# State-space scan and feed-forward kernel on eight cores: first transfers issued by ScalarE as well, TensorE waits for two weights, first inputs in one slot, transfers of SyncE in another order

## What was changed

ScalarE issues the load of the per-row constants at the start, and the loads of the output weights and the output bias once the first two weights have landed; those two get a signal of their own, which TensorE waits for in step 1 and GpSimd in the first feed-forward step. TensorE's wait for weights is for two loads and stands ahead of the first projection. ScalarE issues the write of tile 0's dx parts and the first load of dx rows, which waits for one of the two zeroing jobs and not both. SyncE loads A's rows after the first rows of delta. All first inputs are made in slot 15 of step -1 (they were in slots 4 to 12). In every step SyncE loads the next step's first delta rows ahead of the store of the output, and the second half of them ahead of the write of b. The constants of the feed-forward part are made at the end of step -2, one step earlier.

```diff
--- before.py
+++ after.py
@@ -69,7 +69,8 @@
     UC = P // UNITS
     NK = INNER // 2
     EPS = 1e-5
-    WEIGHT_LOADS = 4
+    WEIGHT_LOADS = 2
+    LOAD_FIRST_DX = 4
     LEAD, LAG = 3, 2
     RING = 5
     C_RING = 4
@@ -81,7 +82,7 @@
 
     EXP_T, SUM_U, LN_U, RECIP_U, TURN_DX_FIRST, TURN_DX = 0, 1, 2, 3, 4, 9
     DX_REST, DELTA_FIRST = 9, 8
-    FIRST_INPUTS = (4, 4, 5, 6, 8, 9, 11, 12)
+    FIRST_INPUTS = (15,15,15,15,15,15,15,15)
 
     Y_TURN, PLACE_C = 2, 4
     MIX, ADD_X = (13, 14), (13, 14, 15)
@@ -192,11 +193,11 @@
 
         (per_row_loaded, weights_loaded, ident_zeroed, ident_made, rows_zeroed, a_rows_zeroed, c_zeroed,
          setup_dve, setup_act, setup_done, a_split, a_written, a_loaded, ffn_setup, ffn_biased, diag_made,
-         ffn_ready) = (
+         ffn_ready, late_weights) = (
             sig(name, 0) for name in (
                 "per_row_loaded", "weights_loaded", "ident_zeroed", "ident_made", "rows_zeroed", "a_rows_zeroed",
                 "c_zeroed", "setup_dve", "setup_act", "setup_done", "a_split", "a_written", "a_loaded", "ffn_setup",
-                "ffn_biased", "diag_made", "ffn_ready"))
+                "ffn_biased", "diag_made", "ffn_ready", "late_weights"))
 
 
         exponent_filled = sig("exponent_filled", 16)
@@ -408,6 +409,25 @@
 
             return b_parts[:, a, :, :].rearrange("p h (b c) -> p (h b) c", c=NS)[:, 0:2 * H2:3, :]
 
+        def load_dx(queue, st, k):
+
+            if not is_chunk(2 * st.r + 2 + k):
+                return
+            queue.wait_ge(*st.of(dx_written, 1))
+            queue.wait_ge(*st.of(input_filled, 0, 8 * k + 8))
+            for g in range(G):
+                lo = (2 * g + k) * QT * P
+                queue.dma_start(dx_rows[32 * g:32 * g + TERMS, k, g, :, :].rearrange("p q c -> p (q c)"),
+                             all_parts_thrice(dx_dram[st.r + 1, :, lo:lo + QT * P])
+                             ).then_inc(rows_loaded[k].handle, 16)
+
+        def write_dx(queue, st):
+            queue.wait_ge(*st.of(dx_last, 2))
+            for g in range(G):
+                queue.dma_start(token_group(dx_dram[st.r + 2], g),
+                             dx_parts[g:P:G, :, :, :].rearrange("p h a c -> p (h a) c")
+                             ).then_inc(dx_written.handle, 16)
+
         Step.setup = setup_done
         block = ctx.enter_context(nc.Block())
 
@@ -415,11 +435,8 @@
         def _(sp):
 
             sp.dma_start(x_in[:, :], x[0:P, :]).then_inc(x_loaded.handle, 16)
-            sp.dma_start(per_row_sb[:, :], per_row).then_inc(per_row_loaded.handle, 16)
-            loads = [sp.dma_start(dst, src).then_inc(weights_loaded.handle, 16) for dst, src in (
-                (x_proj_sb[:, :], x_proj), (wdt_sb[:, :], dt_proj), (out_proj_sb[:, :], out_proj),
-                (bout_sb[:, :], bout.to_broadcast([P, D])))]
-            assert len(loads) == WEIGHT_LOADS
+            sp.dma_start(x_proj_sb[:, :], x_proj).then_inc(weights_loaded.handle, 16)
+            sp.dma_start(wdt_sb[:, :], dt_proj).then_inc(weights_loaded.handle, 16)
 
             def write_a():
 
@@ -460,19 +477,6 @@
                                  every_part_thrice(b_dram[st.r + 1, :, lo:lo + QT * P])
                                  ).then_inc(rows_loaded[k].handle, 16)
 
-            def load_dx(st, k):
-
-                if not is_chunk(2 * st.r + 2 + k):
-                    return
-                sp.wait_ge(*st.of(dx_written, 1))
-                sp.wait_ge(*st.of(input_filled, 0, 8 * k + 8))
-                for g in range(G):
-                    lo = (2 * g + k) * QT * P
-                    sp.dma_start(dx_rows[32 * g:32 * g + TERMS, k, g, :, :].rearrange("p q c -> p (q c)"),
-                                 all_parts_thrice(dx_dram[st.r + 1, :, lo:lo + QT * P])
-                                 ).then_inc(rows_loaded[k].handle, 16)
-
-
             def write_b(st):
                 sp.wait_ge(*st.of(b_last, 2))
                 for g in range(G):
@@ -488,13 +492,6 @@
                         delta_parts[:, :, :, k * TC:(k + 1) * TC].rearrange("p a h t -> p (a h) t")
                     ).then_inc(delta_written.handle, 16)
 
-            def write_dx(st):
-                sp.wait_ge(*st.of(dx_last, 2))
-                for g in range(G):
-                    sp.dma_start(token_group(dx_dram[st.r + 2], g),
-                                 dx_parts[g:P:G, :, :, :].rearrange("p h a c -> p (h a) c")
-                                 ).then_inc(dx_written.handle, 16)
-
             def load_x(tile):
                 sp.dma_start(x_in[:, :], x[tile * P:(tile + 1) * P, :]).then_inc(x_loaded.handle, 16)
 
@@ -508,21 +505,19 @@
                 next_x(Step(-3))
                 write_a()
                 write_b(Step(-2))
-                load_a()
                 next_x(Step(-2))
                 load_b(Step(-1), 0)
-                write_dx(Step(-2))
                 write_delta(Step(-2))
+                write_b(Step(-1))
+                sp.wait_ge(*Step(-1).of(delta_written, 1))
                 sp.wait_ge(rows_zeroed.handle, 2)
-                load_dx(Step(-1), 0)
-                sp.wait_ge(*Step(-1).of(delta_written, 1))
                 load_delta(Step(0), 0, 0)
-                write_b(Step(-1))
+                load_a()
                 load_b(Step(-1), 1)
-                load_dx(Step(-1), 1)
+                load_dx(sp, Step(-1), 1)
                 load_delta(Step(0), 0, 1)
                 next_x(Step(-1))
-                write_dx(Step(-1))
+                write_dx(sp, Step(-1))
                 write_delta(Step(-1))
                 write_b(Step(0))
 
@@ -532,26 +527,26 @@
                 if is_tile(r + LEAD + 1):
                     next_x(st)
                 load_b(st, 0)
-                load_dx(st, 0)
+                load_dx(sp, st, 0)
                 load_delta(st, 1, 1)
                 if is_tile(r - 1):
 
                     sp.wait_ge(*st.of(x1_steps, -2, 1))
                     sp.dma_start(x_res[:, :], x[(r - 1) * P:r * P, :]).then_inc(res_loaded.handle, 16)
                 load_b(st, 1)
-                load_dx(st, 1)
+                load_dx(sp, st, 1)
+                sp.wait_ge(*st.of(delta_written, 1))
+                load_delta(Step(r + 1), 0, 0)
                 if is_tile(r - 2):
 
                     sp.wait_ge(*st.of(out_made, -2))
                     sp.dma_start(out[(r - 2) * P:(r - 1) * P, :], y_out[:, :]).then_inc(out_stored.handle, 16)
-                sp.wait_ge(*st.of(delta_written, 1))
-                load_delta(Step(r + 1), 0, 0)
                 if is_tile(r + 2):
-                    write_dx(st)
+                    write_dx(sp, st)
                     write_delta(st)
+                load_delta(Step(r + 1), 0, 1)
                 if is_tile(r + LEAD):
                     write_b(Step(r + 1))
-                load_delta(Step(r + 1), 0, 1)
 
             first_steps()
             for i in range(TILES + LAG):
@@ -564,7 +559,6 @@
         def _(pe):
             mm = pe.matmul
             pe.wait_ge(setup_done.handle, 1)
-            pe.wait_ge(weights_loaded.handle, 16 * WEIGHT_LOADS)
 
             def exponent(st, k, s):
 
@@ -644,6 +638,8 @@
                 r = st.r
                 if r == 0:
                     pe.wait_ge(a_loaded.handle, 16 * G)
+                if r == 1:
+                    pe.wait_ge(late_weights.handle, 16 * WEIGHT_LOADS)
                 if r == LAG:
                     pe.wait_ge(ffn_ready.handle, 1)
                 for k in range(2):
@@ -682,6 +678,8 @@
                                   start=True, stop=True)
                     last.then_inc(x_turned.handle, 1)
                 if slot == PROJECT and is_tile(r + LEAD):
+                    if r == -LEAD:
+                        pe.wait_ge(weights_loaded.handle, 16 * WEIGHT_LOADS)
                     pe.wait_ge(*st.of(x_scaled, LEAD, H2))
                     pe.wait_ge(*st.of(dx_rest, LEAD - 1))
                     xn = xn_t[:, (r + LEAD) % 2, :, :]
@@ -753,10 +751,14 @@
         @block.scalar
         def _(act):
 
+            act.dma_start(per_row_sb[:, :], per_row).then_inc(per_row_loaded.handle, 16)
             act.preload_act_table_set("natural_log_exp_and_others")
             act.wait_ge(per_row_loaded.handle, 16)
             act.activation(a_exp[:, :, :], A_log_sb, ACT.Exp).then_inc(setup_act.handle, 1)
             act.wait_ge(setup_done.handle, 1)
+            act.wait_ge(weights_loaded.handle, 16 * WEIGHT_LOADS)
+            act.dma_start(out_proj_sb[:, :], out_proj).then_inc(late_weights.handle, 16)
+            act.dma_start(bout_sb[:, :], bout.to_broadcast([P, D])).then_inc(late_weights.handle, 16)
 
             def place_input(st, k, s, filled):
 
@@ -834,6 +836,11 @@
 
             def prepare(st, slot):
 
+                if first_of_all(st) and slot == PROJECT - 1:
+                    write_dx(act, st)
+                if st.r == -1 and slot == LOAD_FIRST_DX:
```

(6 more changed lines are left out.)

## The program it belongs to

```python
def forward(x):                                   # x: (32, 512, 256), sequences of 512 tokens
    xin = layernorm(x)
    xn = layernorm(xin) * ln_w + ln_b
    dtr, B, C = split(xn @ w_xproj, (64, 64, 64))
    delta = softplus(dtr @ w_dt + b_dt)           # 256 channels
    A = -exp(A_log)                               # 256 x 64 states
    for t in tokens:
        h = exp(delta[t] * A) * h + (delta[t] * xn[t]) * B[t]
        y[t] = sum_n(h * C[t])
    x = x + (y + xin * Dp) @ w_out
    s = layernorm(x) @ Win + bin                  # 64 units
    g = sum_inner(relu(s * W1 + b1) * W2) + b2    # 16 inner values for each unit
    return x + g @ Wout + bout
```

## Where the time went without the edit

| what | value |
|---|---|
| median of three runs | 772.71 us (772.52 to 772.96) |
| the profiled execution: its own time, its span on the slowest core | 773.09 us, 771.3 us |
| spans of the eight cores | 767.5 to 771.3 us |
| TensorE matmul busy | 656.5 us (85%) |
| VectorE busy | 694.9 us (90%) |
| ScalarE busy | 654.9 us (85%) |
| GpSimd busy | 557.3 us (72%) |
| stretch from 0 to 55.5 us: VectorE, ScalarE, TensorE busy | 27.49, 20.46, 19.71 us |
| stretch from 229 to 578 us (eight steps): VectorE, ScalarE, TensorE busy | 334.95, 324.43, 318.12 us |

### Its profile

One profiled execution on the slowest core, in us unless ns is written; L12 is line 12 of the kernel. 1 busy time (PEld: TensorE's weight loads), 2 busy tenths in 40 slices (PEclk: granted clock), 3 DMA queues, 4 the chain that ended last, 5 costly groups with the idle time before them and its releaser, 6 DMA issues.

```text
span 771.3 us, 16970 instructions; the slowest of 8 cores (767.5 to 771.3 us)
## 1 busy us (share of the span) xinstructions
PE 656.5 (85%) x6560; PEld 345.9 (45%) x6560; DVE 694.9 (90%) x599; ACT 654.9 (85%) x990; POOL 557.3 (72%) x306
## 2 busy tenths in 40 slices
PE   2255998899898989989899989989898989899895
PEld 2222544444454535445454544445454544444473
DVE  6449999999999999999899999999999998989981
ACT  3259798899989999899999999998999989798933
POOL 7619959797988979798788979798697959602100
PEclk9999999999999999999999999999999999999996
DMA  3332222222222221222222121222221122120000
GB/s 85 81 88 75 54 63 62 60 65 57 80 53 71 66 59 64 63 72 52 78 53 70 58 68 64 59 82 48 72 63 58 59 61 66 46 72 34 24 16 14
DMA packets 72146, 46.95 MB, mean 61 GB/s; under 512 B 56057, under 2 KB 62650, under 8 KB 71994
## 3 DMA queue, kind: packets, MB, share of 16 engines
q1 hardware_dynamic: 72066, 45.87, 21.6%
HBM read 34.11 MB, written 11.73 MB: 59 GB/s over the span
## 4 chain that ended last, share of the span: by engine, by line
PE 34%; ACT 21%; DVE 15%; issue 14%; SPq 6%; DMA 6%; POOL 3%; ACTq 0%; DVEq 0%
PE y_ps L638 13%; DVE state L965 13%; ACT decay L780 8%; PE input_ps L599 7%; PE exponent_ps L580 7%; ACT hidden L895 5%; DMA delta_rows<-delta_parts 3%; SPq L447 3%; ACT state L767 2%; SPq L479 2%; PE post_ps L719 1%; ACT c_cols L831 1%; ACT xn_t L854 1%; PE post_ps L743 1%; DMA dx_parts<-dx_parts_sb 1%
## 5 line engine op out<-in xcount | busy, mean ns | idle before, releaser
L965 DVE TENSOR_TENSOR_SCAN state<-decay,state 128x1040 f32<-128x1040 f32 x256 | 611.8, 2412 | 21.3 <-ACT decay L780 13.0
L767 ACT ACTIVATE state<-input_ps 128x1024 f32<-128x1024 f32 x248 | 276.8, 1116 | 48.1 <-PE input_ps L599 44.6
L638 PE MATMUL y_ps<-state,c_cols 128*32 128x128 f32 x3968 | 280.8, 411 | 18.5 <-DVE y_tok L981 10.2
L780 ACT ACTIVATE decay<-exponent_ps 128x1024 f32<-128x1024 f32 x252 | 262.1, 1040 | 6.8 <-PE exponent_ps L580 6.1
L580 PE MATMUL exponent_ps<-delta_rows,a_rows 128*128 128x256 bf16 x1008 | 154.1, 276 | 45.7 <-ACT decay L780 35.0
L638 PEld LDWEIGHTS y_ps<-state,c_cols 128*32 128x32 f32 x3968 | 124.8, 119 | 103.1 <-issue 71.9
L599 PE MATMUL input_ps<-dx_rows,b_rows 128*128 128x512 bf16 x504 | 155.4, 391 | 1.9 <-ACT state L767 1.9
L1123 POOL COPY state<-state 128x64 f32<-128x64 f32 x56 | 96.0, 1714 | 75.1 <-DVE state L965 75.1
L580 PEld LDWEIGHTS exponent_ps<-delta_rows,a_rows 128*128 128x128 bf16 x1008 | 88.4, 98 | 116.7 <-ACT decay L780 87.2
L599 PEld LDWEIGHTS input_ps<-dx_rows,b_rows 128*128 128x128 bf16 x504 | 29.2, 98 | 111.2 <-issue 83.9
L341 POOL TENSOR_SCALAR x_ln<-x,moments,rstd 128x256 f32<-128x256 f32 x14 | 69.7, 4975 | 1.5
(11 more groups left out here) (128 smaller groups left out, 567.2 us busy)
## 6 DMA issues: line engine op xcount, KB each, us to landing
b_rows<-b_parts SPq DMA_DIRECT2D x128, 72.0 KB
dx_rows<-dx_parts SPq DMA_DIRECT2D x128, 72.0 KB
delta_rows<-delta_parts SPq DMA_DIRECT2D x256, 36.0 KB
b_parts<-b_parts_sb SPq DMA_DIRECT2D x64, 48.0 KB, 1.9
dx_parts<-dx_parts_sb SPq DMA_DIRECT2D x64, 48.0 KB, 2.0
delta_parts<-delta_parts_sb SPq DMA_DIRECT2D x32, 96.0 KB, 2.2
x_in<-in_x SPq DMA_DIRECT2D x16, 128.0 KB, 2.2
x_res<-in_x SPq DMA_DIRECT2D x16, 128.0 KB, 2.2
```

The source lines that it names most:

```text
L638: last = mm(y_ps[32 * g:32 * g + 32, 0:P], c_cols[:, kp, t, :], state[:, kp, :, 1 + G * (2 * s + n) + g], start=(s == 0 and n == 0), stop= ...
L767: act.activation(state[:, (k + 1) % 2, :, 1 + 2 * G * s:1 + 2 * G * (s + 1)], filled[:, :].rearrange("p (t d) -> p d t", t=2 * G), ACT.Copy)\
L780: act.activation(decay[:, s % 4, :, 1:W], exponent_of(st, k, s)[:, :].rearrange("p (d t) -> p d t", t=TC), ACT.Exp).then_inc(decay_made.ha ...
L965: dve.tensor_tensor_scan(stretch, decay[:, s % 4, :, :].rearrange("p d t -> p (d t)"), stretch, 0.0, ALU.mult, ALU.add).then_inc(scanned.h ...
```

## On the chip

Faster: a run takes 1.6% less time than it did.

The changed kernel takes 760.09 us (759.21 to 761.38, four runs); beside it the kernel before took 772.62 us. The ratio is 0.984, with a 95% interval of 0.9823 to 0.9857: 12.5 us faster.

A forecast was written before the change was run, and what follows sets the result against it. The start was taken as bound by a chain of transfers, the steady steps by VectorE with ScalarE and TensorE close behind. 772.7 less 8 (start) less 8 (steady) gave about 757 us, range 749 to 765.

The forecast's parts named there:

- steady term: Steady steps: second half of delta rows issued 4 to 5 us earlier; 0.6 us in 13 steps, 8 us.
- start term: Stretch ahead of the first decay: first decay near 46 us, not 54.58; 8 us gained.
- the ceiling given: Steady steps: VectorE busy 41.9 of 43.6 us in a step, so at most about 1.2 us can be had.
- The later store of the output: Steady steps: costs nothing, as the output's tile is written again a step later.
- The early transposes: Start: TensorE's first transposes wait for normalised x, not the output bias at 9.5 us; about 2 us earlier.
- The dx write: Start: issued by ScalarE with A's rows out of the way, starts some 4 us earlier, lands in about 3 us.
- The dx rows: Start: they land near 35 us, not 41.8.
- the eight first inputs: Start: made in a row, not mixed with tile 2's preparation, they take about 9 us.
- The first decay: End of the start stretch: comes near 46 us, not 54.58.
- the one on A's rows: Start: A's rows, loaded late, should still land by 40 us.

## Review

### Why the prediction was right, and where a term was off

The prediction said that the time would fall by 16 us, 8 at the start and 8 in the steady steps, to 757 us; it fell by 12.5 us, to 760.09. The direction and both places were right. The steady term had the right mechanism, and the right size partly by luck; the start term was too large, 8 us for the 3.6 to 5.0 us that the runs and traces show.

**Main cause.** Two thirds to three quarters of the gain come from one line of SyncE's program: the second half of the next step's delta rows issued ahead of the write of b. With that swap alone in the kernel before, the time was 762.96 us for 772.11, 9.2 us less, and TensorE's 13 waits for these rows (10.3 us) were gone; with that swap alone undone in the changed kernel it was 768.46 us, 8.4 us more than the 760.09 of the whole change. The kernel with all of the change but the swap was 3.6 us faster than the kernel before (2.4 to 4.9 by its interval); its steps were as long as before, so this is the earlier start. (By the traces the median core of the changed kernel is 5.0 us ahead when step 1 begins, and gains 8.0 us in the steps.) No run undid one of the changes at the start alone, so how the earlier start divides among them is read from the traces only.

**Steady steps: the mechanism held, the size partly by luck.** It was said that SyncE stood idle from 312.7 us while the load waited behind the write of b until 318.3 us, that the load could come 4 to 5 us earlier, that TensorE's 13 waits for delta rows (10.3 us) would go, and that of each wait some 0.6 us would reach the end. The load now follows the write of delta at once, the waits are gone, and an ordinary step takes 43.2 us where it took 43.7, near the 0.6 us. But by the median core eight such steps, 3 to 6, 8 to 10 and 12, gave 4.2 us together; another 4.0 us came from three steps that the sum did not know, steps 2, 7 and 11. They had taken 44.2 to 44.8 us: in them the four issues of the write of b take 2.8 to 3.7 us on most cores and not 2.55, next to a transfer of the instruction queue, and the load behind them took that over. With the load ahead they are 43.2 us like the rest. Neither does the ceiling given, 1.2 us a step, follow from its figures: 43.6 less 41.9 us is 1.7, and those three steps fell by 1.1 to 1.5 us. The steady part came to 8.0 to 9.2 us.

**The later store of the output: held.** It was said to cost nothing. With the store late and the swap undone, the steps were those of the kernel before (43.65 us in step 5 for 43.74), so it neither costs nor gives.

**Start: right up to the first decay.** The early transposes were said to come 2 us earlier; they came at 7.60 us for 9.55. The dx write, issued by ScalarE, went out at 21.29 us, 4.2 us earlier, and landed by 26.6 us where it had been 34.8. The dx rows were said to be there near 35 us and came at 37.3; the eight first inputs were said to take 9 us and took 9.1 (37.38 to 46.5 us). The first decay was said to come near 46 us and came at 46.29. (Of the start before it was said that no engine is busy for more than half of it; GpSimd was, for 29.52 of 55.5 us.)

**Start: the term that was mis-sized.** The 8 us by which the first decay came earlier were booked as gained, as if all that follows would be ready in time. The median core's first scan came 7.1 us earlier, its second only 4.6, and the parts of the change other than the swap are worth 3.6 us. The step that failed is the one on A's rows: loaded late, they were said to land by 40 us, and landed at 45.5. That by itself held up little: with A's rows there at 41.5 us, in the run with 18 rows told below, the first decay came at 46.17 us. What was late were the transfers behind them: the dx rows of the second chunk, for which TensorE waited 3.51 us, and the x tile, for which VectorE waited 3.20 us ahead of the second scan.

The kernel before had shown as much, in its timeline and, below the dots, in its waits up to 60 us:

```profile
18.62 3.07 SPq L436 DMA_DIRECT2D a_rows<-a_parts  x4
...
21.73 0.57 SPq L499 DMA_DIRECT2D x_in<-in_x  x1
...
DVE stats L1051 <- DMA x_in<-in_x: 5.3, 1, 5.3
```

By the records of the semaphores A's rows landed at 31.83 us there, 13.2 us after the first issue, and 13 of the x tile's 16 parts at 24.20 us, the last three at 30.96 to 32.17. In the changed kernel A's rows are issued from 31.77 us and land 13.7 us later. The prediction counted that the dx write would land sooner with A's rows out of its way, as it did, in 3.3 us for 7.31, but not that what now stands behind A's rows would land later. Another order does not mend it: with A's rows issued after both, the x tile landed some 9 us earlier, but A's rows only at 51 us, the first scan came at 53.3 us and the time was 762.74 us. It is the shape of the loads. Each load of A's rows reads six rows three times over and completes in three parts; of the x tile behind them, 13 of 16 parts were there 2.6 us after the issue and the last three 7.9 to 8.9 us after it. With A's parts kept three times in DRAM, so that each load reads 18 rows once, the loads completed in nine parts, A's rows were there at 42 us, the second scan followed the first by 3.4 us again, and the time was 756.96 us: some 3 us of what the forecast had counted and the change did not bring. Even there the x tile's last three parts came 3.6 to 4.6 us after its issue. The dx rows ahead of it are still six rows read three times over; whether that keeps it late is open, as no run changed it.

The Trainium skill, DMA: Bandwidth & Descriptors, section Rules for kernel authors, warns that an outermost dimension of c copies below 16 confines a transfer to at most c engines. The three and nine completions in this case's traces agree with it, and the fall from 760.09 to 756.96 us is what it was worth here.

**What bounds it now.** In 347.70 us, eight middle steps of the changed kernel, VectorE is busy for 341.0 to 342.2 us on six cores, 98%, and for 337.5 us on the other two, 97%; on the cores of the kernel before it was 333.6 to 336.5 of 349.00 us, 96%. About 0.7 to 0.8 us of a step is left on the six, 1.3 us on the two.

### What to carry to other kernels

When one queue issues all transfers in program order, look for a load that stands behind a write with a later wait: read when the queue went idle and what the load behind it was needed for. Here 10 us of waits on an engine that was not the fullest were worth 8 to 9 us at the end: the chain that ended last ran through these loads step after step. When a start is brought forward, add up not only what the first unit of work needs but what the second needs, and by when it lands; and judge a transfer by how many parts it lands in, not by its bytes alone. A transfer that was slow in the trace before, and held up what stood behind it, did the same here at its new place: look at what will stand behind it there.

### What the runs showed of the hardware

A transfer of 128 KB that stands behind a few loads in the same queue can be 13/16 landed after 2.6 us and complete only after 8.9 us, its last three parts coming late; over the whole program such a transfer completed in 2.2 to 2.4 us (median). The issue of four transfers by SyncE, 2.5 to 2.6 us as a rule, took 2.8 to 3.9 us in 86 of the 96 cases looked at (three steps on eight cores in four runs), and in exactly these a 16 KB transfer of the instruction queue started 1.3 to 2.0 us after the first issue. That it is the cause no run here shows.
